# Loading the key weights ahead of the rest, halving the first context piece, and moving the query bias, the unit matrices and one router product

## What was changed

The packed input is laid out with the key weights and the key bias first, and they get a transfer and a semaphore of their own; x, the unit matrix, the query bias and the masks follow in a second one. The first context chunk comes as two transfers of one unit each, and three context transfers instead of two are issued by ScalarE. VectorE and GpSimd swap which of two key buffers they fill with constants, and VectorE scales the key weights before it touches x. The query bias is picked by two products of 8 columns without broadcast, scaled by VectorE, and added by VectorE to the projections, whose input now carries the scale. The query projections of seven groups move from behind k3 to behind k6, their last split becomes a unit of its own (q2), m0 moves behind k7, and x ahead of k1. GpSimd rearranges the query weights after its first key unit. ScalarE makes the two scaled copies of the unit matrix ahead of k4; VectorE made them behind q1. In the tail the router's bias product is issued ahead of the second norm's product.

```diff
--- before.py
+++ after.py
@@ -76,22 +76,24 @@
 ORDER = [(x.rstrip("0123456789"), int(x.lstrip("kvmqx") or 0)) for x in (
-    "k0 k1 x k2 q0 k3 q1 k4 k5 k6 m0 k7 m1 k8 v0 k9 m2 m3 k10 v1 k11 m4 m5 k12 v2 k13 m6 m7 v3 v4 "
-    "m8 m9 v5 v6 m10 m11 v7 v8 m12 m13 v9 m14 m15").split()]
+    "k0 x k1 k2 q0 k3 k4 k5 k6 q1 k7 m0 q2 m1 k8 v0 k9 m2 m3 k10 v1 k11 m4 m5 k12 v2 k13 m6 m7 v3 v4 m8 "
+    "m9 v5 v6 m10 m11 v7 v8 m12 m13 v9 m14 m15").split()]
 UNITS = [x for x in ORDER if x[0] in "kv"]
...
     UNIT_BANK.append(min(allowed, key=lambda b: max([m for m in range(n) if UNIT_BANK[m] == b], default=-1)))
+
+CTX_PIECES = ((0, 1), (1, 2)) + tuple((u, u + 2) for u in range(2, U, 2))
+WQP_AFTER = 0
 WARM = 8
...
-A_COLS = dict(x=D, ident=P, bk=1, bq=GROUPS, maskq=4, wk=D, wv=D, wq=GROUPS * STK)
-A_FIRST = A_COLS["x"] + A_COLS["ident"] + 1 + GROUPS + 4
+A_COLS = dict(wk=D, bk=1, x=D, ident=P, bq=GROUPS, maskq=4, wv=D, wq=GROUPS * STK)
 B_COLS = dict(sel=2 * VW, vb=1, bo=D, lamq=2 * SUB, lamk=2 * SUB, wo=D, awq=D, awk=D, awv=D, awo=2 * D,
...
@@ -510,13 +518,15 @@
                 mixture_bias(pe, bank(b), b, 0, 8 * T)
+            pe.matmul(bank(5)[0:T, 0:E], d_("ones", 1)[:, 0:T], d_("rb2", 1), start=True, stop=False,
+                      skip_group_check=True)
             for n in range(2):
...
             pe.wait_ge(x2_done, 1)
-            add_to_bank(pe, y_bank, x2[:, :])
+            pe.matmul(y_bank, ident[0:T, 0:T], x2[:, :], start=False, stop=False, skip_group_check=True)
             pe.wait_ge(w_split, len(SPLITS))
@@ -549,8 +559,6 @@
             pe.wait_ge(hr_done, 1)
-            pe.matmul(bank(5)[0:T, 0:E], d_("ones", 1)[:, 0:T], d_("rb2", 1), start=False, stop=False,
-                      skip_group_check=True)
             for f in range(FC):
@@ -727,7 +735,8 @@
         def load_context(engine, c):
-            engine.dma_start(ctxT[:, CK * c:CK * c + CK], ctx_in[:, CK * c:CK * c + CK]).then_inc(ctx_in_s[c], 16)
+            k0, k1 = UK * CTX_PIECES[c][0], UK * CTX_PIECES[c][1]
+            engine.dma_start(ctxT[:, k0:k1], ctx_in[:, k0:k1]).then_inc(ctx_in_s[c], 16)
@@ -748,10 +757,10 @@
-            A_WV, A_WQ = A_AT["wv"][0], A_AT["wq"][0]
-            for s0, s1, s in ((0, A_WV, a_in_s), (A_WQ, A_N, wq_in)):
+            A_X, A_WV, A_WQ = A_AT["x"][0], A_AT["wv"][0], A_AT["wq"][0]
+            for s0, s1, s in ((0, A_X, wk_in), (A_X, A_WV, a_in_s), (A_WQ, A_N, wq_in)):
                 sp.dma_start(wa[:, s0:s1], a_in[:, s0:s1]).then_inc(s, 16)
-            for c in range(2, CHUNKS):
+            for c in range(3, len(CTX_PIECES)):
                 load_context(sp, c)
@@ -793,13 +802,9 @@
             nc.gpsimd.memset(negmax[:, :, :].rearrange("p a n -> p (a n)"), 0.0).then_inc(nm_zero, 1)
-            nc.gpsimd.memset(kst[:, 1, :].bitcast(F32), MPAIR).then_inc(kst_set[1], 1)
+            nc.gpsimd.memset(kst[:, 0, :].bitcast(F32), MPAIR).then_inc(kst_set[0], 1)
             pool.wait_ge(power_set, 1)
             deviation(pool, 0)
-            pool.wait_ge(wq_in, 16)
-            for g in range(1, GROUPS):
-                nc.gpsimd.tensor_copy(wqp[:, STK * g:STK * g + STK].rearrange("p (s d c a) -> p s d c a", s=2, c=2, a=2),
-                                      by_rows(a_("wq")[:, STK * g:STK * g + STK])).then_inc(wqp_done, 1)
             for u in range(1, U, 2):
@@ -808,6 +813,12 @@
                                         ALU.subtract).then_inc(klo_odd, 1)
+                if n == WQP_AFTER:
+                    pool.wait_ge(wq_in, 16)
+                    for g in range(1, GROUPS):
+                        nc.gpsimd.tensor_copy(
+                            wqp[:, STK * g:STK * g + STK].rearrange("p (s d c a) -> p s d c a", s=2, c=2, a=2),
+                            by_rows(a_("wq")[:, STK * g:STK * g + STK])).then_inc(wqp_done, 1)
             pool.wait_ge(q_part, 1)
@@ -865,7 +876,7 @@
         def _(act):
-            for c in range(2):
+            for c in range(3):
                 load_context(act, c)
@@ -877,6 +888,10 @@
             for kind, u in ORDER:
+                if (kind, u) == ("k", 4):
+                    act.wait_ge(a_in_s, 16)
+                    nc.scalar.copy(ident16[:, :], ident).then_inc(id16_done, 1)
+                    nc.scalar.activation(ident_m[:, :], ident, ACT.Copy, scale=1.0 / MSCALE).then_inc(idm_done, 1)
                 if kind in "kv":
@@ -891,10 +906,10 @@
                 elif (kind, u) == ("q", 1):
-                    act.wait_ge(q_ps, 2)
-                    act.wait_ge(qmask, 3)
+                    act.wait_ge(q_biased, 1)
+                    act.wait_ge(qmask, 2)
                     nc.scalar.activation(qlow[:, 1:GROUPS, :], q_psum(1, GROUPS), ACT.Copy,
-                                         scale=mlow16[:, 0:1]).then_inc(q_low, 1)
+                                         scale=mlow[:, 0:1]).then_inc(q_low, 1)
@@ -950,29 +965,30 @@
             nc.vector.memset(stats[:, 8:9], D * EPS).then_inc(eps_set, 1)
-            nc.vector.memset(kst[:, 0, :].bitcast(F32), MPAIR).then_inc(kst_set[0], 1)
+            nc.vector.memset(kst[:, 1, :].bitcast(F32), MPAIR).then_inc(kst_set[1], 1)
+            dve.wait_ge(wk_in, 16)
+            nc.vector.tensor_scalar(wk16[:, :], a_("wk"), SCALE_IN, None, ALU.mult).then_inc(wk_done, 1)
+            nc.vector.tensor_scalar(bk16[:, :], a_("bk"), SCALE_IN, None, ALU.mult).then_inc(wk_done, 1)
             dve.wait_ge(a_in_s, 16)
             nc.vector.bn_stats(stats[:, 0:6], a_("x")[0:T, :]).then_inc(ln_s, 1)
-            nc.vector.tensor_scalar(bk16[:, :], a_("bk"), SCALE_IN, None, ALU.mult).then_inc(wk_done, 1)
             dve.wait_ge(ln_s, 1)
...
                                   by_rows(ident[:, 0:STK])).then_inc(pick_done, 1)
-            nc.vector.tensor_scalar(wk16[:, :], a_("wk"), SCALE_IN, None, ALU.mult).then_inc(wk_done, 1)
             by_sub = ident[:, ROW0:ROW0 + 2 * KROWS].rearrange("p (s a r) -> p a s r", s=2, a=2)
...
                                     ALU.add).then_inc(qmask, 1)
-            dve.wait_ge(qmask, 2)
-            nc.vector.tensor_scalar(mlow16[:, :], mlow[:, :], SCALE_IN, None, ALU.mult).then_inc(qmask, 1)
+            dve.wait_ge(bq_ps, 1)
+            nc.vector.tensor_scalar(bq16[:, :], bias_ps, SCALE_IN, None, ALU.mult).then_inc(bq_done, 1)
             dve.wait_ge(ln_s, 3)
...
             def split_queries(g0, g1, done):
-                nc.vector.scalar_tensor_tensor(out=qpart[:, g0:g1, :], in0=q_psum(g0, g1), scalar=SCALE_IN,
-                                               in1=qlow[:, g0:g1, :], op0=ALU.mult, op1=ALU.subtract).then_inc(done, 1)
+                nc.vector.tensor_tensor(qpart[:, g0:g1, :], q_psum(g0, g1), qlow[:, g0:g1, :],
+                                        ALU.subtract).then_inc(done, 1)
@@ -998,24 +1014,29 @@
                     dve.wait_ge(xnT_ps, 1)
-                    nc.vector.tensor_copy(xnT[:, :], bank(1)[:, 0:T]).then_inc(xnT_done, 1)
+                    nc.vector.tensor_scalar(xnT[:, :], bank(1)[:, 0:T], SCALE_IN, None, ALU.mult).then_inc(xnT_done, 1)
                 elif (kind, u) == ("q", 0):
                     dve.wait_ge(q_ps, 1)
-                    dve.wait_ge(qmask, 3)
-                    nc.vector.tensor_scalar(qlow[:, 0:1, :], q_psum(0, 1), mlow16[:, 0:1], None,
-                                            ALU.mult).then_inc(q0_s, 1)
+                    dve.wait_ge(qmask, 2)
+                    dve.wait_ge(bq_done, 1)
+                    nc.vector.tensor_scalar(qlow[:, 0:1, :], q_psum(0, 1), bq16[:, 0:1], mlow[:, 0:1],
+                                            ALU.add, ALU.mult).then_inc(q0_s, 1)
                     dve.wait_ge(q0_s, 1)
-                    split_queries(0, 1, q0_s)
+                    nc.vector.scalar_tensor_tensor(out=qpart[:, 0:1, :], in0=q_psum(0, 1), scalar=bq16[:, 0:1],
+                                                   in1=qlow[:, 0:1, :], op0=ALU.add, op1=ALU.subtract).then_inc(q0_s, 1)
                     dve.wait_ge(q0_s, 2)
...
                 elif (kind, u) == ("q", 1):
+                    dve.wait_ge(q_ps, 2)
+                    nc.vector.tensor_tensor(q_psum(1, GROUPS), q_psum(1, GROUPS),
+                                            bq16[:, 1:GROUPS].unsqueeze(2).to_broadcast([P, GROUPS - 1, T]),
+                                            ALU.add).then_inc(q_biased, 1)
+                elif (kind, u) == ("q", 2):
                     dve.wait_ge(q_low, 1)
                     split_queries(1, GROUPS, q_part)
-                    nc.vector.tensor_copy(ident16[:, :], ident).then_inc(id16_done, 1)
-                    nc.vector.tensor_scalar(ident_m[:, :], ident, 1.0 / MSCALE, None, ALU.mult).then_inc(idm_done, 1)
                 elif kind == "m":
@@ -1048,7 +1069,8 @@
                 bank_read(pe, UNIT_BANK[i], i)
-                pe.wait_ge(ctx_in_s[u // 2], 16)
+                if u in [u0 for u0, _ in CTX_PIECES]:
```

(24 more changed lines are left out.)

## What the kernel has to compute

```python
x = x + xattn(layernorm(x), ctx, ctx)   # ctx: 6272 x 128, 16 heads, two softmax maps per head
x = x + attn(layernorm(x))              # 64 x 64, relative position bias
x = x + ffn(layernorm(x))               # router over 8 experts, top 2

# in xattn:
q = query @ qw.T + qb
k = key @ kw.T + kb
v = value @ vw.T + vb
diff_weights = softmax(q1 k1) - lam * softmax(q2 k2)
output = (diff_weights @ v * (1 - LAMBDA_INIT)) @ out_proj_weight.T + out_proj_bias

# in ffn:
logits = relu(x @ rw1 + rb1) @ rw2 + rb2
vals, ids = top_k(logits, 2)
y = sum over the two experts of softmax(vals) * expert(x)
```

## The kernel as it stood

| quantity | before |
|---|---|
| time, median of 3 runs | 186.0 us (185.91 to 187.58) |
| time of the profiled execution | 187.62 us |
| span of the profiled execution | 185.5 us |
| PE busy | 175.8 us, 95% of the span |
| DVE busy | 144.3 us, 78% |
| ACT busy | 132.7 us, 72% |
| POOL busy | 85.8 us, 46% |
| share of PE in the chain that ended last | 77% |
| share of DVE in that chain | 6% |

### Profiler output for the unedited kernel

The page is one execution under the profiler, slowest core; times in us unless marked ns, Lnnn a source line. Parts: engine busy times, 40 slices in busy tenths (PEclk is TensorE's granted clock), DMA queues, the critical chain, the costliest instruction groups (busy, mean ns, idle before and its releaser), DMA issues.

```text
span 185.5 us, 5695 instructions
## 1 busy us (share of the span) xinstructions
PE 175.8 (95%) x2475; PEld 91.9 (50%) x2475; DVE 144.3 (78%) x206; ACT 132.7 (72%) x259; POOL 85.8 (46%) x79
## 2 busy tenths in 40 slices
PE   7999999889899999999999999999999998998993
PEld 2354568554344344344354345435434554675892
DVE  6467888978999999999999999999993011354382
ACT  3266564497779989989997997997999995032240
POOL 6466569102999999899999991000000000101000
PEclk9999999999999999999999999999999999669999
DMA  5987875776035425336235002200000020000000
GB/s 175 417 323 219 229 237 178 242 224 224 14 81 209 117 57 177 115 117 201 89 117 170 6 2 85 96 0 4 0 4 0 21 45 0 0 4 2 4 4 7
DMA packets 7432, 19.52 MB, mean 105 GB/s; under 512 B 2032, under 2 KB 4592, under 8 KB 7024
## 3 DMA queue, kind: packets, MB, share of 16 engines
q1 hardware_dynamic: 5888, 13.79, 22.7%
q0 software_dynamic: 1232, 4.46, 7.8%
q10 hardware_dynamic: 288, 0.92, 1.6%
HBM read 15.11 MB, written 3.25 MB: 99 GB/s over the span
## 4 chain that ended last, share of the span: by engine, by line
PE 77%; issue 7%; DVE 6%; ACT 5%; DMA 2%; POOLq 0%; POOL 0%
PE acc L1140 26%; PE ring L1124 15%; PE p L1092 11%; PE ring L1052 6%; DVE mx L980 5%; PE ring L1061 3%; PE acc L1061 3%; ACT probs L919 2%; DMA wa<-a_in 2%; PE p L440 2%; PE acc L411 2%; ACT probs L910 1%; PE ring L1108 1%; PE p L1052 1%; PE p L546 1%
## 5 line engine op out<-in xcount | busy, mean ns | idle before, releaser
L980 DVE TENSOR_REDUCE mx<-p 128x2 f32<-128x896 f32 x112 | 117.3, 1088 | 4.5 <-PE p L1092 4.3
L919 ACT ACTIVATE probs<-ring 128x512 f32<-128x512 f32 (+1 forms) x182 | 94.0, 571 | 9.7 <-PE ring L1124 9.0
L1140 PE MATMUL acc<-probs,vall 128*18 128x256 f32 x768 | 59.0, 385 | 0.7 <-ACT probs L910 0.4
L1092 PE MATMUL p<-kst,qraw 64*128 64x448 f16 x224 | 40.0, 351 | 1.4 <-DVE mx L980 1.3
L1124 PE MATMUL ring<-qmax,kst 64*128 64x128 f16 x718 | 40.1, 219 | 1.1 <-ACT probs L919 0.4
L1124 PEld LDWEIGHTS ring<-qmax,kst 64*128 64x128 f16 x718 | 23.0, 94 | 36.4 <-ACT probs L919 30.3
L614 POOL TENSOR_TENSOR rstd<-mv,power 64x1 f32<-64x1 f32 x3 | 1.7, 557 | 60.8 <-DVE mv L620 58.7
L837 POOL TENSOR_SCALAR ctxT<-ctxT 128x1024 f32<-128x1024 f32 (+1 forms) x9 | 23.6, 2623 | 4.0 <-DMA ctxT<-w_in 3.4
L1140 PEld LDWEIGHTS acc<-probs,vall 128*18 128x18 f32 x768 | 13.7, 96 | 21.3 <-ACT probs L919 14.3
L1092 PEld LDWEIGHTS p<-kst,qraw 64*128 64x128 f16 x224 | 11.9, 94 | 6.9 <-issue 3.2
L1052 PE MATMUL ring<-ctxT,wk 128*128 128x448 f32 x24 | 11.3, 565 | 0.0
(11 more groups left out here) (216 smaller groups left out, 182.7 us busy)
## 6 DMA issues: line engine op xcount, KB each, us to landing
kst<-key_parts SPq DMA_DIRECT2D x12, 392.0 KB, 3.9
ctxT<-w_in POOLq DMA_DIRECT2D x8, 512.0 KB, 4.4
key_parts<-kparts SPq DMA_DIRECT2D x7, 448.0 KB, 3.2
ctxT<-ctx_in SPq DMA_DIRECT2D x5, 448.0 KB, 7.3
ctxT<-ctx_in ACTq DMA_DIRECT2D x2, 448.0 KB, 4.9
kst<-kparts SPq DMA_DIRECT2D x14, 56.0 KB, 2.6
wb<-b_in SPq DMA_DIRECT2D x1, 614.5 KB, 7.7
kst<-key_parts SPq DMA_DIRECT2D x2, 224.0 KB, 3.1
```

Of the source, the lines that this page charges most:

```text
L919: nc.scalar.activation(probs[:, q % PROBS, s, 0:n, :], bank(RING_BANK[e])[:, 0:n * COLS].rearrange("p (i n) -> p i n", n=COLS), ACT.Exp, s ...
L980: nc.vector.tensor_reduce(mx[:, g % 2, :, u], p1[:, n % 2, :, 0:UK], AX.X, ALU.max).then_inc(p1_empty, 1)
L1092: last = pe.matmul(p1[:, n % 2, s, 0:UK], qraw[tile(s), g, :], kst[tile(s), g % KBUF, UK * u:UK * u + UK], start=True, stop=True)
L1140: last = pe.matmul(sums_ps[row:row + 2 * VW, :, :], vall[:, t, g, :], probs[:, q % PROBS, :, i, :], start=(t < 4), stop=(t >= KT - 5), ski ...
```

## Measured

Faster: a run takes 0.56% less time than it did.

The changed kernel takes 184.94 us (median of 10 runs, 184.31 to 186.02); the kernel before took 185.94 us in the same comparison (10 runs, 185.54 to 187.80). The ratio is 0.9944, with a 95% interval of 0.9921 to 0.9967: 1.0 us, or 0.6%, faster. Three of the ten executions of the kernel before took 187.56 to 187.80 us; the median of its other seven is 185.74 us, and against that the gain is 0.8 us.

A forecast was written before the change was run, and what follows sets the result against it. The prediction took TensorE to bound the opening once it has data. Its terms, -0.75 + 0.3 - 0.2, summed to about -0.65 us, giving 185.3 us with a range of 184.2 to 186.5 us.

The forecast's parts named there:

- A shift of the first key product should pass to the end nearly whole.: Opening to end: TensorE is full after the first key product, and VectorE's later reductions would start earlier too.
- the later query products stay hidden: nothing: Opening: moving the query projections later costs no time; the term is zero.
- Bias products saved: 0.75 us by one piece of the chain.: Opening: broadcast bias products of 0.75 and 0.31 us go, two narrow ones estimated at 0.3 us remain; 0.75 us saved.
- Splitting the load can bring that second part in a few tenths later; I charge 0.3 us.: Opening: the second load, with the unit matrix that the small bias products await, may land later; 0.3 us lost.
- TensorE's queue holds the first key product behind the small bias products and the warming products.: Opening: the key weights' own load saves nothing by itself; bias products await the second load, warming runs until 5.61 us.
- Router's product, 0.2 us.: Tail: the router's bias product, 0.21 us on the chain, moves in front of a wait; 0.2 us saved.

The follow-up runs named there:

- the kernel before again: The kernel before, unchanged, run again to read the clock and span of each execution; 185.56 us (12 runs).

## Review

### Why the prediction's time came out nearly right, and which steps of it failed

The forecast was 185.3 us, a gain of 0.65 us; measured were 184.94 us and a gain of 1.0 us. Of that, about 0.2 us is three executions of the kernel before near 187.6 us; without them the gain is 0.8 us. The main cause is a path that is shorter by three separate pieces, and the two in the tail are the larger part. The router's bias product gives 0.21 us: 8.34 us instead of 8.55 us between the experts' products and the mixture. An idle stretch of VectorE in the tail, in code that the diff does not touch, is 0.36 us shorter. The opening gives the rest, and its size is less sure. The first maximum row, where the long middle part begins, stands at 35.07 us on average in four traces with the old opening (34.85, 35.25, 35.19, 34.99) and at 34.68 us in three with the new one (34.97, 34.69, 34.39), which would be 0.39 us. But at full clock the median span of the kernel before is 183.5 us (32 executions) or 183.7 us (28, in another comparison), and that of the changed kernel 182.8 us (nine). Of these 0.7 to 0.9 us the part behind the maximum row gives 0.6 us (148.03 us instead of 148.65 us), which leaves 0.1 to 0.3 us for the opening by this estimate.

- **"A shift of the first key product should pass to the end nearly whole."** Only from the first maximum row on. From there to the last sums of the attention every trace takes 121.3 us, whichever opening it has. But inside the opening the shift was eaten: 1.37 us at the first key product, 0.55 us at the first value unit, 0.28 us at the maximum row, when the changed kernel is set against a full-clock trace of the kernel before.
- **The failed step: "the later query products stay hidden: nothing".** The change moves the query projections of seven groups behind the seventh key unit and the split of their result behind the first pass of scores. That put a chain ahead of the first value unit, which needs the bank that the split frees: a reduction of 1.09 us, then the split of 0.54 us. TensorE idled for 0.58 us there, in all four traces with this order, and the first value unit itself then took 1.16 us instead of 0.89 us. In the changed kernel's own trace it also idled for 0.26 us at the first pass, whose key stack landed at 14.52 us. With the split put ahead of the first pass, the 0.58 us vanished and the unit took 0.89 us again, but the first pass then waited 0.65 us for its key stack, and no gain shows in the time (184.90 us against 184.94 us). So two things hold the new order, the split and right behind it the key stack. The full windows of the profile before said only that TensorE had no idle time in the old order; they said nothing of the new one.
- **Bias products saved: 0.75 us by one piece of the chain.** The mechanism is right, the size small. The two pieces took 1.06 us in the trace that the forecast used and 1.24 us in a second trace of the same kernel, and 0.21 us in the changed kernel.
- **"Splitting the load can bring that second part in a few tenths later; I charge 0.3 us."** Right for the split of the load alone, wrong in sign for the whole change. With the key weights first and whole context chunks VectorE took x at 5.67 us, in one trace, against 4.90 to 5.38 us in four traces with the old loads. The halved first chunk, which the forecast left out of this term, more than gave that back: 4.74 us in the changed kernel. Its cost came at the other end of the queue. The value weights, issued at 5.27 us and 8.9 us on the way, landed at 14.2 us; before they were issued at 4.62 us and landed after 8.0 us, at 12.6 us, and with whole chunks again they landed at 12.6 us.
- **TensorE's queue holds the first key product behind the small bias products and the warming products.** Right: the warming ended at 5.67 us in the chain, the bias products at 5.88 us, and the first key product followed at once.
- **Router's product, 0.2 us.** Right: 0.21 us, and 0.20 us when it was moved alone.
- **Not foreseen: 0.36 us in the tail.** The product that scales the second attention starts 1.16 us after the end of VectorE's instruction ahead of it in the kernel before and 0.80 us after it in the changed one. Its two inputs are ready equally early in both, 0.93 and 0.88 us after that instruction's start. The change takes one instruction out of VectorE's program ahead of it: the product is number 193 in the one and 192 in the other, waits included. (The traces' own records put it at 192 and 191; what bears on the argument is the difference of one.) With one tiny clearing added to the changed kernel the idle time was 1.16 us again; with one instruction taken from the kernel before, and its opening as it was, it was 0.80 us.

The near hit is partly luck. The opening was forecast to give 0.45 us (0.75 us less 0.3 us) and gave 0.1 to 0.4 us; the first key product came far earlier than forecast, and waits that were not foreseen took most of it back. The 0.36 us in the tail, which no term held, makes up for that and brings the measured gain above the forecast.

### What to carry to other kernels

An engine without idle time in the profile says that a gain in its queue counts in the present order; when the change also reorders, follow each bank and each buffer to who frees it, and price the new chain. Compare traces stage by stage at landmarks that both kernels have, since a stretch that the diff does not touch can still change. And take a second trace of the kernel before when its profiled execution is not at the median: here 2.5 us between two spans held 0.7 to 1.0 us of effect. Then set the sum of the pieces against the median spans at equal clock: single traces of one opening lay up to 0.6 us apart at the same landmark.

### What the runs showed of the hardware

- **The position of an instruction in an engine's program can cost time.** The instruction is the product that scales the second attention; the traces' own records, waits included, put it one lower than the numbers given here, in every run. In the eight traces at full clock VectorE's product starts 1.16 us after the end of the instruction ahead of it wherever it is number 193 of VectorE's program (the kernel before again, the kernel before with the router's product moved, the changed kernel with one more instruction), and 0.80 us after it wherever it is number 192 (the changed kernel, the same with the router's product put back, with the split ahead of the first pass and with whole chunks, and the kernel before with one instruction less). In the first trace of before, where TensorE had run at 1.2 GHz until 3 to 4 us ahead of this place, it was 1.38 us. What happens at that place is not shown. The DMA queues moved nothing while VectorE waited:

```profile
166.00:167.00 1.00, 0.98 (x14) 0.58 (x14) 0.60 (x3) 0.52 (x2) 0.00 (x0) 1.00 0.00 0
167.00:168.00 1.00, 0.69 (x12) 0.42 (x11) 0.17 (x1) 0.27 (x1) 0.00 (x0) 1.00 0.00 0
```

  These are windows of the kernel before, again (the last two columns are DMA share and GB/s). Right behind them one transfer of an instruction queue (q14 of the profile) follows. GB/s from 168 to 169 us in 40 slices, first the kernel before again, then the kernel after:

```profile
GB/s 0 0 0 0 0 0 0 0 0 0 0 0 0 0 0 0 0 0 0 328 0 0 0 0 0 0 0 0 0 0 0 0 0 0 0 0 0 0 0 0
GB/s 0 0 0 0 0 0 0 0 0 0 328 0 0 0 0 0 0 0 0 0 0 0 0 0 0 0 0 0 0 0 0 0 0 0 0 0 0 0 0 0
```

  It starts 0.64 to 0.68 us after the start of the product in all three full-clock traces with the long idle time, and 1.04 to 1.08 us after it in all five with the short one. Counted from the start of VectorE's copy ahead of the product it is 2.0 to 2.1 us in all eight. So a load of instructions keeps its place while the product moves. Which engine the load serves, and whether it has to do with the delay, no run here shows. The Trainium skill, page "Runtime: NRT & Kernel Launch", section "Instruction fetch mechanics", states that engines refill their instruction memory in blocks of 256 instructions and that crossing a block is mostly hidden. Whether the 0.36 us is such a crossing stays open. It is not hidden: it lengthens the stage from the last sums to the experts' products (15.33 us against 14.97 us).
- **TensorE's warming products begin at 1.2 GHz, and when the clock rises differs between executions.** In the kernel after, the first eight warming products of 512 columns fill 3.60 us of the chain, 0.45 us each, and the last two start 0.42 us apart (4.61 and 5.03 us), about what 1.2 GHz gives; with the router's product put back in the tail, the same code up to there, they start 0.22 us apart (4.52 and 4.74 us), as at 2.4 GHz. The granted clock in the windows reads 1.00 for both, so the spacing of equal products is the better witness there. The broadcast bias products of the seven groups, which the change removes, took 0.75 to 1.15 us in the chains of four traces; that the clock makes this difference is not shown. The Trainium skill, page "TensorE: Matmul & The Clock Gate", Part 1, states that the throttled clock is the default and activity releases it; these starts agree.
- **Smaller first pieces moved the load's time from its head to its tail.** With the first chunk in halves and three issues by ScalarE, VectorE took x at 4.74 to 4.96 us and the last opening load landed at 13.6 to 14.5 us in four traces; with whole chunks it was 5.67 and 12.6 us in one trace, for the same bytes.
